# Spacing the indirect DMAs of the expert results, and putting the row scatters ahead of them

**Profile.** The page is one execution under the profiler, slowest core; times in us unless marked ns, Lnnn a source line. Parts: engine busy times, 40 slices in busy tenths (PEclk is TensorE's granted clock), DMA queues, the critical chain, the costliest instruction groups (busy, mean ns, idle before and its releaser), DMA issues.

```text
span 893.3 us, 36245 instructions
## 1 busy us (share of the span) xinstructions
PE 790.1 (88%) x15170; PEld 486.9 (55%) x15170; DVE 615.2 (69%) x1534; ACT 535.4 (60%) x942; POOL 317.2 (36%) x449
## 2 busy tenths in 40 slices
PE   6879899999989989999998899998999999649895
PEld 3334445544554554555444566566565776538792
DVE  2564876888588677748874978678685786527673
ACT  3445576775857676695465675764658465216552
POOL 2352102422332424254343122336424645715451
PEclk9998999999999999999999999999999999969998
DMA  6995700000000000000001011011100111125524
GB/s 164 381 346 206 262 3 17 25 15 22 21 17 12 27 9 21 13 29 14 21 21 38 20 39 32 10 29 39 52 21 24 48 32 56 43 56 159 169 79 133
DMA packets 50575, 60.77 MB, mean 68 GB/s; under 512 B 6001, under 2 KB 36977, under 8 KB 50033
## 3 DMA queue, kind: packets, MB, share of 16 engines
q1 hardware_dynamic: 35152, 27.06, 10.6%
q10 hardware_dynamic: 10272, 21.14, 6.9%
q0 software_dynamic: 4992, 10.27, 3.4%
HBM read 22.79 MB, written 35.65 MB: 65 GB/s over the span
## 4 chain that ended last, share of the span: by engine, by line
PE 41%; DVE 23%; issue 12%; DMA 8%; POOL 8%; ACT 6%; POOLq 0%; SPq 0%; DVEq 0%; ACTq 0%
DVE row_max L1354 14%; PE ps L957 9%; PE ps L784 6%; POOL eo_rows L1671 5%; PE ps L817 5%; DMA slot_rows<-rows,slots 5%; PE ps L795 3%; PE ps L831 3%; PE ps L840 2%; DMA eo_rows<-eo_t,to_t 2%; PE ps L1041 2%; DVE ctx_tok L1373 1%; PE ps L823 1%; ACT stage L1193 1%; ACT k_head L1098 1%
## 5 line engine op out<-in xcount | busy, mean ns | idle before, releaser
L1354 DVE TENSOR_REDUCE row_max<-ps 128x4 f32<-128x1024 f32 (+1 forms) x256 | 267.5, 1074 | 75.9 <-PE ps L795 51.0
L1193 ACT ACTIVATE probs<-ps 128x1024 f32<-128x1024 f32 x128 | 130.8, 1026 | 64.4 <-PE ps L817 62.5
L1671 POOL DMA_INDIRECT eo_rows<-eo_t,to_t x92 | 89.8, 976 | 103.4 <-ACT eo_t L1234 76.3
L784 PE MATMUL ps<-bias_t,ch 64*32 64x512 f16 x2048 | 107.3, 392 | 14.8 <-DVE row_max L1354 8.0
L1193 ACT ACTIVATE stage<-ps 128x1024 f32<-128x1024 f32 x96 | 97.4, 1030 | 20.7 <-PE ps L823 20.0
L1657 POOL DMA_INDIRECT slot_rows<-rows,slots x64 | 64.6, 1010 | 106.9 <-DMA slot_rows<-rows,slots 65.2
L957 PE MATMUL ps<-probs,v_pad 128*32 128x256 f32 x1024 | 82.3, 395 | 0.2
L1033 PE MATMUL ps<-xT_t,wgu_hi 128*128 128x256 f16 x276 | 76.4, 277 | 6.6 <-ACT xT_t L1220 2.0
L1228 ACT ACTIVATE gate_t<-ps 128x256 f32<-128x256 f32 x138 | 51.7, 383 | 45.5 <-PE ps L1035 39.1
L1035 PE MATMUL ps<-xT_t,wgu_lo 128*128 128x256 f16 x276 | 76.1, 276 | 0.0
L1034 PE MATMUL ps<-xT_t,wgu_hi 128*128 128x256 f16 x276 | 76.1, 276 | 0.0
(11 more groups left out here) (166 smaller groups left out, 1521.1 us busy)
## 6 DMA issues: line engine op xcount, KB each, us to landing
slot_rows<-eo_g ACTq DMA_DIRECT2D x1, 12642.0 KB, 48.5
slot_rows<-eo_g ACTq DMA_DIRECT2D x1, 7998.0 KB, 25.9
x_t<-slot_rows SPq DMA_DIRECT2D x46, 129.0 KB, 2.2
eo_g<-eo_rows SPq DMA_DIRECT2D x16, 256.0 KB, 3.3
xT<-in_x SPq DMA_DIRECT2D x16, 128.0 KB, 2.2
kept<-resid SPq DMA_DIRECT2D x16, 128.0 KB, 1.8
resid_b<-kept SPq DMA_DIRECT2D x16, 128.0 KB, 2.3
out_dram<-outT SPq DMA_DIRECT2D x16, 128.0 KB, 2.0
```

What stands on the lines that cost most here:

```text
L784: eng.matmul(ps[HR * c:HR * (c + 1), two[r], :].rearrange("p (j s) -> p j s", j=2), csth("flip")[half, :], bias_t[half, way, 2 * g:2 * g + ...
L1193: eng.activation(probs[a][:, 2 * (k % 2):2 * (k % 2) + 2, :], both_of("c%d" % a, i, "e%d" % k), ACT.Exp).then_inc(z["exp"], 1)
L1354: ins = eng.tensor_reduce(row_max[a][:, qt, 4 * g:4 * g + 4].rearrange("p (r j) -> p r j", r=2), of_heads, AX.X, ALU.max)
L1671: eng.indirect_dma_start(out=eo_rows, out_offset=bass.IndirectOffsetOnAxis(ap=to_t[:, done % 4, t:t + 1].bitcast(U32), axis=0), in_=eo_t[: ...
```

**Starting point.**

| | before |
|---|---|
| time, median of 3 | 892.65 us |
| profiled execution, its own time | 895.08 us |
| its span | 893.3 us |
| PE busy | 790.1 us (88%) |
| DVE busy | 615.2 us (69%) |
| ACT busy | 535.4 us (60%) |
| POOL busy | 317.2 us (36%) |
| backs, L1671: 92, from 516.6 to 875.9 us | 89.8 us busy, mean 976 ns |
| scatters, L1657: 64, from 157.9 to 788.6 us | 64.6 us busy, mean 1010 ns |

**Computes.**

```python
logits = xf @ w_router
topw, topi = jax.lax.top_k(jax.nn.softmax(logits, axis=-1), 2)
topw = topw / jnp.sum(topw, axis=-1, keepdims=True)
combine = jnp.sum(jax.nn.one_hot(topi, 8) * topw[..., None], axis=1)
g = jax.nn.silu(jnp.einsum('td,xdh->txh', xf, wg))
u = jnp.einsum('td,xdh->txh', xf, wu)
eo = jnp.einsum('txh,xhd->txd', g * u, wd)
out = jnp.einsum('txd,tx->td', eo, combine)
```

**Modification.** In the model of time, a back also waits for the last back's landing until the last item's `rows` operation has been placed, and a `back0` is passed over while it would still be under way when a ready scatter could start. In the program, `ring_free` puts a wait for the preceding indirect DMA before every scatter or back whose place is not after that operation. Since the model places all instructions, the order on every engine may change from the first back on.

```diff
         while ready:
             best = None
+            waiting = min((t for k, t in ready.items() if rowwise(k) == "scatter"), default=math.inf)
             for k, t in ready.items():
...
                 if rowwise(k):
-                    t = max(t, landed["scatter"], landed["back"] if rowwise(k) == "scatter" else 0.0)
+                    alone = rowwise(k) == "scatter" or ("h", B - 1, "rows") not in place
+                    t = max(t, landed["scatter"], landed["back"] if alone else 0.0)
+                    if rowwise(k) == "back" and k[2] == "back0" and t + LANDS > waiting:
+                        continue
                 if best is None or (t, line(k)) < best[:2]:
                     best = (t, line(k), k, bank)
...
         def ring_free(eng, *key):

             at = ROWWISE.index(key)
-            if at and "h" in (key[0], ROWWISE[at - 1][0]):
+            if at and ("h" in (key[0], ROWWISE[at - 1][0]) or PLACE[key] <= PLACE["h", B - 1, "rows"]):
                 eng.wait_ge(*landed(ROWWISE[at - 1]))
```

**Estimate beforehand.** PE was taken to bound the kernel to about 700 us, then POOL's chain of waits from 720 to 791 us to decide; 7.5 us from earlier scatters less 2.5 us for backlog gave 5 us gained: 887.5 us, range 879 to 897.

**Outcome.** Change in run time: +2.9%.

The changed kernel takes 918.43 us (median of 10 runs) against 892.58 us for the kernel before, timed beside it: ratio 1.0291, 95% interval 1.0255 to 1.0328. It is 2.9% slower, by some 26 us. The profiled execution has a span of 917.7 us, against 893.3 us.

A forecast was written before the change was run, and what follows sets the result against it.

The forecast's parts named there:

- Where it is decided: From 720 to 791 us the chain of waits through POOL decides; before, to about 700 us, held POOL has slack.
- Scatters first: Item 15's first scatter, 10.0 us after its rows, could start about 7.5 us earlier; load, PE and end follow.
- Two result buffers: One or two more part 0 tiles fall behind the last scatters; some PE work precedes part 1: 2.5 us taken back.
- A wait in POOL's own order: After 700 us, some 20 backs can each delay last items' norms and contexts 1.3 us; half of 26 us: about 901.

**Why the prediction was wrong.**

The prediction was 887.5 us, faster by 5; measured were 918.4 us, slower by 26.

Two kinds of indirect DMA matter below, both issued by POOL: scatters write an item's rows to the experts' order, and backs write a tile's results from SBUF buffers back to token order.

- *Where it is decided: the stretch up to the landing of the last item's rows, not the tail; up to about 700 us the waits have slack.* Right for the stretch: it grew from 275.2 to 302.1 us, and the tail changed by 2.5 us only. The slack was too small: the second attention of item 13 was already 8.7 us late (706.15 against 697.48 us).
- *Scatters first start the last item's scatters about 7.5 us sooner after its rows are made.* Right as a mechanism: the gap fell from 10.0 to 3.4 us, by 6.5 us. With scatters-first alone, however, with no spacing of the backs and no new waits, the load of the next part's first tile moved only 2.6 us forward, and the time stayed within noise (892.9 us, ratio 0.9978, 0.9951 to 1.0005).
- *Two result buffers only cost a backlog of one or two tiles more, 2.5 us of PE work.* This is the step that failed. The prediction named the two buffers, but let the results that find no buffer cost only their own matmul time later. They stay in PSUM meanwhile, the banks into which PE writes: 159 us in all over the 27 tiles of the first part, 10 us before. The attention of the last items needs the same banks, and the second attention of item 14 was done 39.5 us late, that of item 15 36.5 us. With the new order and no new wait results stay 139 us, and item 14 is 27.2 us late.
- *A wait in POOL's own order may hold up POOL's other work; at the worst 901 us.* By its own terms, half of 26 us and no gain from the scatters, that sum is 892.65 + 13 = 905.7 us and not 901. The waits do cost. Put alone into the old order they gave 929.4 us, and 919.5 us with more buffers, so that ScalarE and VectorE no longer waited for late landings; most of the cost is not theirs, and POOL is what is left. In the changed kernel, whose order was placed around the waits, they are the smaller part by the medians: with the new order and no new waits it took 911.2 us. The difference of the ratios, 1.0291 less 1.017, is some 11 us.

The main cause of the outcome: spacing the backs to the pace of a landing, with two SBUF buffers for results, leaves finished results in PSUM, and the scheduler places the last items' attention late for want of banks. It is shown from two sides. With four result buffers and the rule for the waits kept, the kernel took 895.7 us, level with the kernel before (ratio 1.0001, 0.997 to 1.0033), results stayed 19 us in PSUM, and nothing was put off into the tail (709 PE rows there, 708 before). With two buffers and the same rule, but a scheduler that makes no result before it can leave, it took 904.9 us (ratio 1.0104, 1.003 to 1.0177) and the last item's first scatter started 31 us earlier than in the changed kernel (775.5 against 806.4 us). What is then left of the loss is in the tail, into which tiles were put off: it is 115.2 us long instead of 102.1.

Why a wait slows the backs is in the trace of the kernel before: two backs of one tile start 1.4 us apart (771.09 and 772.48), while scatters, which wait for each other, start 2.5 and 2.7 us apart (780.78, 783.30, 786.04). In the changed kernel two backs of one tile start 2.5 us apart as well (747.37 and 749.86). The Trainium skill, on the page "DMA: Bandwidth & Descriptors", in "Anatomy of one DMA — SWDGE (gpsimd) path", puts a fixed cost of about 2.0 us on each such DMA, most of it the receipt of the write; the trace of the kernel before, with a median of 2.4 us from a scatter to its landing, agrees. The spacing of 2.5 us is close to that time: a back that waits pays it once more.

Left open: how the 11 us that the waits add to the new order divide between POOL's own work and the two engines that wait for landings (in the changed kernel DVE waits 17.6 us for landings at the index copy, 11.7 before, and ACT 16.2 us at the result copy, 5.9 before). Deeper buffers in the program alone were not run in that order. Open, too, is what still holds item 14's second attention 12.0 us late with four buffers in model and program; the time came out level there, with PE's wait for the next part's first tile at 5.8 us instead of 17.2.

**What to carry to other kernels.**

When transfers are made slower or put later, follow the data back through every buffer ahead of them: once the SBUF buffers are full, results stay in PSUM, and the bill comes from whoever shares the banks, not from the transfers. Before serialising such transfers, give the results enough buffers, or don't make them before they can leave. And a wait must not be tried in an order that was placed without it: here the same rule for waits cost 34 us in the old order and nothing visible in the time in an order placed for them, with buffers enough.

**What was not expected.**

- Adding only the waits to the old order is no better than the whole change, and by the medians slower (929.4 against 918.4 us; ratios 1.036 and 1.0291, with intervals that just overlap).
- Scatters-first alone, which starts the load of the next part 2.6 us earlier, brought no gain beyond the spread of the runs (890.3 to 897.4 us).
- By the medians, more than half of the loss is there without a single new wait in the program (911.2 us with the new order alone), while DVE and ACT then wait for landings less than before the change. None of the ten longest lines of that kernel's wait table of PE is more than 2 us longer than its counterpart before: time lost in the order itself shows up here as late starts, and as 51 filler matmuls in PE's gaps instead of 12, from the first back to the landing of the last item's rows.
